# Transformer block with expert-choice experts: new order of gathers, ranking steps and first expert products at the handover

## What was changed

- Top-k, second half: 17 of its steps (not 24) run in slots 58 to 63 (not 61 to 63, eight each), five of them in slots 58 to 60 and twelve in slots 61 to 63. The other 30 run three to an expert group in groups 0 to 9 (not four to a group in 0 to 5); the conversion `rows` is in group 10, ahead of its `down` steps, and `rowst` at the start of group 11 (not 6).
- The seven early gathers are in slots 55, 56, 57, 59, 60, 61, 62; the gather of group 7 comes behind the last attention output.
- In the expert part gathers of groups below 16 are issued eight groups ahead, those from 16 on five groups ahead: none in groups 8 to 10, and the last in group 26 (not 23).
- The first w1 split and the `pick` of group 0 are earlier, in slot 61. `h` of group 0 has its third tile in place 6 of slot 63 (behind the last attention sums, not ahead of them), and the `pick` of group 1 is in slot 63. The four `h` tiles of group 1 are interleaved with the last `yt` and `o` steps. SyncE loads the weights of visit 1 at slot 63.
- SyncE, not GpSimd, waits at the end for the scatters to land.

```diff
--- before.py
+++ after.py
@@ -86,10 +86,9 @@
 
 RANK_PLACES = [2, 7]
 RANK_FIRST = 29
-FETCH_PLACES = (0, 2, 4, 6)
-FETCH_FIRST = NG - PICKS - 1
-RANK_ENDS = {61: (1, 2, 3, 4, 6, 7, 8, 9), 62: (1, 2, 3, 4, 6, 7, 8, 9), 63: (1, 2, 3, 4, 6, 7, 8, 9)}
-RANK_LATE = 24
+FETCHES = {55: (0, 2, 4, 6), 56: (0, 2, 4, 6), 57: (0, 2, 4, 6), 59: (0, 2, 4, 6), 60: (0, 2, 4, 6), 61: (0, 2, 4, 6), 62: (0, 2, 4, 6)}
+RANK_ENDS = {58: (8,), 59: (4, 8), 60: (4, 8), 61: (1, 3, 5, 7, 9), 62: (1, 3, 5, 7, 9), 63: (3, 5)}
+RANK_LATE = 17
 
 
 def routing_steps(G):
@@ -118,8 +117,8 @@
     if NG - G == 5:
         out += [(0, ("w_load", 0, 0))]
     out += [(t, ("moe", step, 0)) for t, step in MOE_EARLY.get(G, ())]
-    if 0 <= G - FETCH_FIRST < PICKS - 1:
-        out += [(t, ("fetch", G - FETCH_FIRST, m)) for m, t in enumerate(FETCH_PLACES)]
+    if G in FETCHES:
+        out += [(t, ("fetch", list(FETCHES).index(G), m)) for m, t in enumerate(FETCHES[G])]
     return out
 
 
@@ -148,20 +147,19 @@
 
 
 MOE_EARLY = {
-    61: ((3, ("w", 0, 0)), (6, ("w_low", 0, 0))),
-    62: ((1, ("w", 0, 1)), (4, ("w_low", 0, 1)), (6, ("pick", 0, 0)), (7, ("pick", 0, 1))),
-    63: ((0, ("h", 0, 0)), (0, ("h", 0, 1)), (1, ("h", 0, 2)), (8, ("h", 0, 3)))}
+    61: ((1, ("w", 0, 0)), (3, ("w_low", 0, 0)), (8, ("pick", 0, 0)), (9, ("pick", 0, 1))),
+    62: ((1, ("w", 0, 1)), (4, ("w_low", 0, 1))),
+    63: ((0, ("w_early", 1, 0)), (0, ("w_early", 1, 1)), (0, ("h", 0, 0)), (0, ("h", 0, 1)), (6, ("h", 0, 2)), (8, ("h", 0, 3)), (9, ("pick", 1, 0)), (9, ("pick", 1, 1)))}
 
 
 def epilogue_steps():
 
     moe = lambda steps: [("moe", step, 0) for step in steps]
-    picks = [("pick", 1, dt) for dt in range(DT)]
-    placed = {step for places in MOE_EARLY.values() for _, step in places} | set(picks)
+    placed = {step for places in MOE_EARLY.values() for _, step in places} | set([("gather", FETCHED, 0)] + [("h", 1, ft) for ft in range(FT)])
     left = [s for body in range(E) for s in expert_steps(body) if s not in placed]
-    return [("xadd", B - 1, 0), ("yt", B - 1, 0)] + [("fetch", PICKS - 1, j) for j in range(GB4)] \
-        + [("gather", 0, 0), ("gather", 1, 0), ("yt", B - 1, 1)] + moe(picks) \
-        + [("o", B - 1, tt) for tt in range(TT)] + moe(left)
+    return [("yt", B - 1, 0), ("gather", 0, 0), ("gather", 1, 0), ("yt", B - 1, 1), ("moe", ("h", 1, 0), 0), ("xadd", B - 1, 0)] \
+        + [("o", B - 1, 0), ("moe", ("h", 1, 1), 0), ("o", B - 1, 1), ("moe", ("h", 1, 2), 0), ("o", B - 1, 2)] \
+        + [("moe", ("h", 1, 3), 0), ("o", B - 1, 3)] + [("moe", ("gather", FETCHED, 0), 0)] + moe(left)
 
 
 def pair_steps(i):
@@ -403,7 +401,7 @@
             attention = Attention(
                 pv_ready, scoret_ready, score_done, exp_done, yraw_done, shared_done,
                 filled_so_far[0:2])
-            sp_moe, pool_moe, pool_end, act_moe, dve_moe, pe_moe = experts(
+            sp_moe, pool_moe, results_landed, act_moe, dve_moe, pe_moe = experts(
                 nc, sem, ident, banks, moe, xn_dram, out_rows, room, attention)
 
             FIRST, PER_PAIR = UN * 3, UN * GB * 2
@@ -519,6 +517,7 @@
                                 sp.dma_start(moe.w_raw[w], moe.w_view[w][0]).then_inc(moe.w_in[w], 16)
 
                 program(sp, steps)
+                results_landed(sp)
 
             @block.gpsimd
             def _(pool):
@@ -594,7 +593,6 @@
                                                     ALU.add).then_inc(xres_done, 1)
 
                 program(pool, steps)
-                pool_end(pool)
 
             @block.scalar
             def _(act):
@@ -1080,7 +1078,9 @@
                 program(pe, steps)
 
 
-RANK_GROUPS = 6
+RANK_GROUPS = 11
+AHEAD = (8, 5)
+FETCHED = len(FETCHES)
 
 
 def expert_steps(body):
@@ -1097,15 +1097,13 @@
             out += [("w", v + 1, 0), ("w_low", v + 1, 0)]
         if n + 1 < EG * E:
             out += [("pick", n + 1, dt) for dt in range(DT)]
-        if n + PICKS < EG * E:
-            out.append(("gather", n + PICKS, 0))
+        out += [("gather", n + lead, 0) for half, lead in enumerate(AHEAD)
+                if FETCHED <= n + lead < EG * E and (n + lead) // (VISITS // 2 * PER_VISIT) == half]
         if n + 2 < EG * E:
             out.append(("select", n + 2, 0))
-        out += [("rank", n, 0)] * (n < RANK_GROUPS)
+        out += [("rank", n, 0)] * (n < RANK_GROUPS - 1) + [("rows", 1, 0)] * (n == RANK_GROUPS - 1)
         for j in range(GB4 // 2):
-            out += [("down", n - 1, j)] * (n >= 1) + [("rank", n, 1)] * (n < RANK_GROUPS and j == 0)
-        if n == RANK_GROUPS - 1:
-            out.append(("rows", 1, 0))
+            out += [("down", n - 1, j)] * (n >= 1) + [("rank", n, j + 1)] * (n < RANK_GROUPS - 1)
         if not second and v >= 1:
             out += [("w", v, 1), ("w_low", v, 1)]
     return out + [("down", n, j) for j in range(GB4 // 2) if body == E - 1]
@@ -1174,7 +1172,7 @@
     rank_step, rows_ready, rows_in, gates_in = sem("rank_step"), sem("rows_ready"), sem("rows_in"), sem("gates_in")
 
     def sp_step(sp, kind, n, k):
-        if kind == "w" and n >= 1:
+        if kind == ("w" if n >= 2 else "w_early") and n >= 1:
             sp.wait_ge(w_done[k], n)
             sp.dma_start(moe.w_raw[k], moe.w_view[k][n % E]).then_inc(w_in[k], 16)
 
@@ -1183,7 +1181,8 @@
         if kind == "gather":
             if n == EG * E // 2:
                 pool.wait_ge(rows_in, 1)
-            pool.wait_ge(pick_ready, DT * (n - PICKS + 1))
+            if n >= PICKS:
+                pool.wait_ge(pick_ready, DT * (n - PICKS + 1))
             for j in range(GB4):
                 gather(nc, moe, xn_dram, n, j)
         elif kind == "down":
@@ -1201,9 +1200,9 @@
                     out_offset=bass.IndirectOffsetOnAxis(ap=moe.rows[:, first + j, e:e + 1], axis=0),
                     in_=mixed[grp][:, j, :], in_offset=None, compute_op=ALU.add).then_inc(added[grp], 16)
 
-    def pool_end(pool):
+    def results_landed(sp):
         for g in range(EG):
-            pool.wait_ge(added[g], 16 * GB4 * E)
+            sp.wait_ge(added[g], 16 * GB4 * E)
 
     def act_step(act, kind, n, k):
         if kind == "w":
@@ -1232,11 +1231,11 @@
                 dve.wait_ge(gates_in, 1)
             select(nc, moe, n)
         elif kind == "rank":
-            for m in (RANK_LATE + 4 * n + 2 * k, RANK_LATE + 4 * n + 2 * k + 1):
-                if m < RANK_OPS:
-                    if m > RANK_LATE:
-                        dve.wait_ge(rank_step, m - RANK_LATE)
-                    rank(nc, moe, m).then_inc(rank_step, 1)
+            m = RANK_LATE + 3 * n + k
+            if m < RANK_OPS:
+                if m > RANK_LATE:
+                    dve.wait_ge(rank_step, m - RANK_LATE)
+                rank(nc, moe, m).then_inc(rank_step, 1)
         elif kind == "rows":
             dve.wait_ge(rank_step, RANK_OPS - RANK_LATE)
             nc.vector.tensor_copy(moe.top_row[:], moe.top_at[:]).then_inc(rank_step, 1)
@@ -1334,7 +1333,7 @@
                     last = nc.tensor.matmul(DOWN[k][:, D * t:D * t + D], a, b, start=m == 0, stop=m == len(todo_mm) - 1)
             last.then_inc(down_ready, 1)
 
-    return sp_step, pool_step, pool_end, act_step, dve_step, pe_step
+    return sp_step, pool_step, results_landed, act_step, dve_step, pe_step
 
 
 _INS = ["L0_attn_hidden_states", "L0_attn_q_a", "L0_attn_q_b", "L0_attn_k_a", "L0_attn_k_b", "L0_attn_v_w",
```

## The program it belongs to

```python
# x: (16, 512, 256) f32; 16 heads of 16; 8 experts of width 512, capacity k = 512 * 2 // 8 = 128
xn = layernorm(x)
att = softmax(causal(q @ k.T / 4))              # q, k: low-rank projections of xn, per head
y = (att @ v) @ o_w.T + o_b
probs = softmax(einsum('bsd,ed->bse', xn, choice_w))
G, I = top_k(swapaxes(probs, -1, -2), 128)      # each expert takes its 128 best tokens of each batch
x_in = take_along_axis(xn, I)                   # gather
h = silu(einsum('bekd,edf->bekf', x_in, w1))
x_mlp = einsum('bekf,efd->bekd', h, w2)
out = x + y + zeros.at[b_idx, I].add(G[..., None] * x_mlp)   # scatter-add
```

## Baseline

| What | Value |
|---|---|
| Time, median of 3 runs | 1193.69 us (1191.64 to 1194.41) |
| Profiled execution: time, span | 1191.25 us, 1189.5 us |
| Busy over the span: TensorE, VectorE, ScalarE, GpSimd | 1129.0 (95%), 993.2 (83%), 672.7 (57%), 706.2 (59%) us |
| Mean granted TensorE clock | 0.984 |
| TensorE busy in 900 to 1150 us | 250 of 250 us |
| GpSimd busy in 900 to 1150 us | 205.9 of 250 us |
| First product of expert group 6, of expert group 31 | at 853.38 us, at 1155.99 us |
| Last scatter: issued at, runs | 1178.68 us, 1.55 us |

### Profiler output for the unedited kernel

How to read it: one execution, slowest core, us unless ns; L and a number is a source line. 1 busy time by engine, 2 the same in 40 slices (tenths; PEclk the granted TensorE clock), 3 DMA queues, 4 the chain that set the end, 5 groups by cost and what they waited for, 6 DMA issues and landing times. The chain is left out here.

```text
span 1189.5 us, 26372 instructions
## 1 busy us (share of the span) xinstructions
PE 1129.0 (95%) x8558; PEld 812.0 (68%) x8558; DVE 993.2 (83%) x3396; ACT 672.7 (57%) x1334; POOL 706.2 (59%) x1021
## 2 busy tenths in 40 slices
PE   7799999999999999999999998889999999999994
PEld 5456666666566565565665664468899999899994
DVE  5889999989999999999999977889867676777762
ACT  4368778667677667677677665723334233333330
POOL 1335445445445445445445477738888888888884
PEclk9899999999999999999999998999999999999997
DMA  8633454354354253353353353245666656666663
GB/s 167 168 104 88 117 140 113 110 151 114 90 147 127 77 147 106 98 150 105 101 144 107 110 156 115 70 124 107 115 115 130 131 115 115 122 125 131 104 88 45
DMA packets 140380, 139.43 MB, mean 117 GB/s; under 512 B 24908, under 2 KB 132052, under 8 KB 140244
## 3 DMA queue, kind: packets, MB, share of 16 engines
q1 hardware_dynamic: 109540, 102.07, 30.6%
q0 software_dynamic: 24576, 33.57, 17.1%
q10 hardware_dynamic: 6128, 2.11, 0.8%
HBM read 53.22 MB, written 33.55 MB: 73 GB/s over the span
## 5 line engine op out<-in xcount | busy, mean ns | idle before, releaser
L848 DVE CUSTOM_DVE_ANT_0 junk<-bank,rowmask 128x256 bf16<-128x256 f32 (+3 forms) x1024 | 443.6, 483 | 24.0 <-PE bank L1012 19.0
L698 ACT ACTIVATE probs<-bank 128x512 f32<-128x512 f32 x640 | 359.7, 598 | 87.0 <-PE bank L1035 68.0
L585 POOL TENSOR_SCALAR_AFFINE_SELECT probs<-probs 128x256 f32<-128x256 f32 (+1 forms) x640 | 228.6, 366 | 290.0 <-ACT probs L698 283.5
L1035 PE MATMUL bank<-qstk,kstk 98*128 98x256 bf16 (+3 forms) x1024 | 249.0, 305 | 6.2 <-DMA qstk<-maxrow 3.0
L1012 PE MATMUL bank<-kstk,qstk 96*128 96x256 bf16 (+3 forms) x1024 | 247.6, 304 | 5.2 <-DVE rowmax L848 4.3
L1199 POOL DMA_INDIRECT out_rows<-mixed,rows x128 | 211.9, 1656 | 55.1 <-issue 36.6
L1223 ACT ACTIVATE hid<-bank 128x512 f32<-128x512 f32 x128 | 76.3, 598 | 167.1 <-PE bank L1316 139.5
L1057 PE MATMUL bank<-probs,vaug 128*32 128x512 f32 (+3 forms) x2048 | 162.5, 441 | 2.5 <-POOL probs L585 2.5
L1035 PEld LDWEIGHTS bank<-qstk,kstk 98*128 98x128 bf16 x1024 | 79.9, 98 | 113.7 <-issue 43.5
L1334 PE MATMUL bank<-w_hi,hid_hi 128*128 128x256 f32 x512 | 147.3, 288 | 0.0
L1334 PE MATMUL bank<-w_hi,hid_lo 128*128 128x256 f32 x512 | 144.9, 283 | 0.0
(11 more groups left out here) (157 smaller groups left out, 2112.5 us busy)
## 6 DMA issues: line engine op xcount, KB each, us to landing
qstk<-qk_part SPq DMA_DIRECT2D x192, 128.0 KB, 2.5
kstk<-qk_part SPq DMA_DIRECT2D x186, 128.0 KB, 2.8
qstk<-in_L_ffn_w SPq DMA_DIRECT2D x32, 512.0 KB
xln<-in_L_attn_hidden_states SPq DMA_DIRECT2D x16, 512.0 KB, 5.0
xn_rows<-xn SPq DMA_DIRECT2D x16, 512.0 KB, 2.9
xres<-in_L_attn_hidden_states SPq DMA_DIRECT2D x16, 512.0 KB
out_rows<-xres SPq DMA_DIRECT2D x16, 512.0 KB
out_rows<-mixed,rows POOLq DMA_INDIRECT x128
```

The source lines that it names most:

```text
L585: nc.gpsimd.affine_select(out=block, in_=block, compare_op=ALU.is_ge, fill=0.0, base=0, pattern=[[0, len(cols)], [1, P]], channel_multipli ...
L698: nc.scalar.activation(probs[n % 2][:, 512 * k:512 * k + 512], SCORET[k % 2][:], ACT.Exp, scale=SCALE).then_inc(exp_done, 1)
L848: last = nc.vector.tensor_tensor_reduce(out=junk[k % 2][:, col:col + width], in0=SCORE[score_bank(UN * n + k)][:, col:col + width], in1=ro ...
L1035: last = nc.tensor.matmul(SCORET[k % 2][:, col:col + width], kstk[b % 2][0:KS + SHIFT, GH * g + h, P * j:P * j + P], qstk[b % 2][0:KS + SH ...
```

## On the chip

New time over old: 0.9904, so faster.

The changed kernel takes 1179.91 us (median of four runs, 1177.3 to 1181.81) against 1192.66 us (1188.8 to 1194.41, four runs) for the one before: ratio 0.9904, 95% interval 0.9879 to 0.9929, so 11.4 us less by the ratio.

The account below looks back on a forecast made before the run. The prediction took TensorE's queue order to bound the kernel, provided GpSimd keeps up. Its terms, 1.75 + 1.7 + 1.4 + 0.8 + 0.9 + 0.3 - 1.0 - 0.5, summed to 5.35 us off: 1188.3 us, range 1183.5 to 1192.5.

Parts of the forecast that it names:

- The ranking result is awaited for 1.75 us at 853 us: Expert groups: with `rows` in group 10 and `rowst` at 11 the result is ready early, 1.75 us off.
- The first product waits 1.72 us for its operand: First `h`: its 1.72 us wait for pt_lo goes, as its `pick` now lies in slot 61; 1.7 us off.
- The 2.92 us wait ahead of the last transpose takes one tile, 1.4 us: Ahead of the last ytr: the third `h` tile moves into the 2.92 us wait, about 1.4 us off.
- The wait for the low part of the attention output, 2.13 us, shrinks by 0.8: Wait for yt_lo: `h` of group 1 fills it but must await its own pt_lo; 0.8 us off.
- Twelve fewer ranking steps in slots 61 to 63 may give a little back: Slots 61 to 63: twelve fewer ranking steps may give a little back; no size in the sum.
- Fewer gaps let the clock stay up, 0.9 us: TensorE's clock, 0.83 in the window looked at, should drop for a shorter time; 0.9 us off.
- Five ranking steps in slots 58 to 60 cost 1 us: VectorE-bound slots 58 to 60: five ranking steps placed there cost about 1 us.
- SyncE's wait at the end is worth 0.3 us: End of the kernel: the final wait on SyncE takes about 0.3 us off.
- GpSimd's backlog uses up its spare time, 0.5 us: GpSimd in the expert groups: its spare 3.5 us at group 30 is about used up; 0.5 us lost.
- The slow outcome of 1200 us: Sixteen gather groups lose 2.2 us each, GpSimd reaches the last scatters about 13 us late; chance of slower 0.07.

## Review

### Why the prediction had the side right and the size wrong

The change made the kernel faster, as forecast, but by 11.4 us (ratio 0.9904, interval 0.9879 to 0.9929) and not by 5.35.

**The main cause is the ranking moved out of the handover from attention to experts.** With the old ranking put back into the changed kernel, all else as changed, the ratio to the kernel before was 0.9965 (0.9941 to 0.9989): about a third of the gain is left. (On the same chip the changed kernel, with only the final wait put back, had 0.9892.) The new ranking alone (with the gathers' new leads), in the kernel before, gave 0.9942 (0.9922 to 0.9961), 6.9 us. The prediction had priced it at 1.75 us for one wait, less 1 us in slots 58 to 60: 0.75 us.

By the traces, twelve fewer steps of 0.68 us on VectorE in the last three attention slots are the larger part. With only the old placing of these steps put back, TensorE waited 2.82 us for the normalised attention output and 2.26 us for the low part of the gathered rows, the clock granted was 0.63 and 0.85 in the two windows of 10 us at that place, and the stretch from the last-but-one attention transpose to the third expert group took 36.2 us instead of 29.5. That is one trace, of the slowest of seven executions; with the whole old ranking back the stretch took 35.4 us.

The prediction's steps, one by one:

- *The ranking result is awaited for 1.75 us at 853 us; that goes.* Right: the ten groups around it took 123.3 us before and 121.5 after. With the old ranking put back it was worth 3.5 us, as the clock also fell behind the wait.
- *The first product waits 1.72 us for its operand; that goes.* Right. It is gone after, and 1.71 us with the old order of the products put back.
- *The 2.92 us wait ahead of the last transpose takes one tile, 1.4 us.* The wait is gone after, but the reading was wrong. It was 0.81 us in both runs that had the old order with the new ranking, so most of it was not there to be filled. And the moved tile uncovered a wait of 1.14 us for GpSimd's masks. What ended the other 2.1 us in the kernel before isn't named in its trace: the record of the attention sums ends at 777.30 us and ScalarE's copy of them starts at 779.48, where it follows by 0.07 us with the new ranking alone. Whether these 2.1 us belong to the old ranking or to that one execution stays open.
- *The wait for the low part of the attention output, 2.13 us, shrinks by 0.8.* About right: 1.10 us of waiting are left in its place. About half of it came of the ranking, as with the old order and the new ranking the wait was 1.57 us.
- *Twelve fewer ranking steps in slots 61 to 63 may give a little back.* This is the step that failed: the relief of VectorE was put at nothing, and with the new order in place it was worth 5.9 to 6.7 us of that stretch. VectorE's queue held eight ranking steps, about 5.4 us, in each of those slots. With the new ranking and the old order of the products the stretch took 31.3 us, with the old ranking and the new order 35.4, with both new 29.5, with both old 35.7. So in these traces the new order was worth 0.3 us without the new ranking and 1.8 us with it. How the ranking acts in the old order is shown less well. There the new ranking took TensorE's waits from 17.0 to 11.9 us: 1.8 us of that is the wait for the ranking result, 0.6 us that for the low part of the attention output, and most of the rest waits whose end the trace of before does not name. The wait for the first product's operand, 1.7 us, did not change.
- *Fewer gaps let the clock stay up, 0.9 us.* Mis-sized. By the windows the clock lacked 5.1 us between 720 and 790 us before and nothing after. The prediction looked at one of these windows (0.83); the two drops in slots 58 to 60 were in the same trace. The Trainium skill, "TensorE: Matmul & The Clock Gate", section "What's actually happening", says that the gate follows how busy TensorE has been, with 1.2 and 2.4 GHz as the two levels; this case's traces agree, as a pair of matmuls that took 0.63 us at a granted clock of 1.00 took 1.05 us behind the wait of 2.92 us.
- *Five ranking steps in slots 58 to 60 cost 1 us.* They cost nothing that shows: without them, in the changed kernel, the stretch took 28.5 us, with them 28.1 and 28.6 us in two traces. The stretch as a whole went from 33.7 to 28.1 us for other reasons. The early gathers had left slot 58, where GpSimd also adds the residual (2.36 us); with the gathers put back the stretch was 31.2 us, TensorE waited 1.60 us for the masks, and the sums behind took 2.51 us instead of 1.71. The other 2.5 us are a second drop of the clock and smaller waits. That drop came behind a wait of 1.61 us for a DMA. All eight traces have that wait and only two the drop, so it may be chance; no run parts it from the smaller waits.
- *SyncE's wait at the end is worth 0.3 us.* Mis-sized: with GpSimd waiting it is 9.3 us from the end of the last scatter's instruction to the end, with SyncE 6.8 us, and each value came back in every trace of its kind. That is 2.5 us. GpSimd's closing drain, 6.60 us in the view of the kernel's last line, began only after GpSimd's wait for the landing of the scatters; with SyncE waiting it ends 6.60 us behind the last scatter's instruction, and the landing costs nothing.
- *GpSimd's backlog uses up its spare time, 0.5 us.* Wrong, it cost nothing. It ran dry by 0.57 us in the groups without gathers, and before the output of group 30 it waited 3.53 us before and after. The slow outcome of 1200 us was far off.

Set against the pair of traces: 4.65 us of waits net of the slots' cost were forecast and 8.5 us measured; 0.9 us of clock and 5.1 measured; 0.3 us at the end and 2.5 measured. That is 16.1 of the 17 us between the attention transpose of group 54 and the end. The timed gain, 11.4 us, is smaller than this pair's 17 us. Likely reasons, not shown by repeated profiles: the trace of before has 1.1 us more than any other in a stretch where the kernels do not differ, the 2.1 us that nothing names, and a drop of the clock that only two of eight traces have.

### What to carry to other kernels

When the bottleneck engine waits several times at a handover, look for the queue that makes the waited-for results, and count what else stands in it: moving work that could be done later out of that queue did more (6.9 us alone, timed) than reordering the bottleneck engine around each wait (1.8 us, by two traces). The same goes for GpSimd: a gather issued ahead of its masks delayed TensorE in slot 58 before and in slot 62 after. A wait of TensorE can cost about as much again in clock behind it, and not in every execution: read the granted clock of every window of the region, not of one. Before a wait is priced from one trace, see whether it has a named cause. Let an engine other than GpSimd wait for the last DMAs; it was worth 2.5 us here.

### What the runs showed of the hardware

GpSimd closes the program with a drain of 6.60 us. In the three traces where GpSimd waits for the scatters to land, it starts behind that wait; in the five where SyncE waits, it ends 6.60 us behind the end of GpSimd's last instruction. The record of its own queue's DRAIN is 6596 ns from 1182.7 us on in the kernel before, and 12737 ns from 1167.1 us on in the changed kernel, where it begins while scatters still run.

VectorE was held up by GpSimd. In the changed kernel, VectorE and GpSimd at the residual addition:

```profile
772.75 3.37 DVE L1263 TENSOR_TENSOR hid_lo<-hid,hid_hi 128x512 fp32r<-128x512 f32 x1
```

```profile
773.20 2.37 POOL L592 TENSOR_TENSOR xres<-xres,ob_all 128x1024 f32<-128x1024 f32 x1
```

and with the early gathers put back into slots 55 to 61, where GpSimd comes to its addition (767.34 to 769.74 us) before the first of these subtractions:

```profile
770.06 0.69 DVE L1263 TENSOR_TENSOR hid_lo<-hid,hid_hi 128x512 fp32r<-128x512 f32 x1
```

The same subtraction takes 3.37 us over the addition and 0.69 us without. It took 3.37 us in all four traces in which the two overlapped so, and never over 0.8 us in the other four. GpSimd's addition was not held up (2.37 us, and 2.40 us without the overlap). On the time the overlap had little effect: the stretch from the last-but-one attention transpose to the third expert group was 29.5 us with it and 27.9 without, but 1.14 us of that is TensorE's wait for GpSimd's masks, which gathers had delayed, and only 0.44 us a wait for VectorE. The Trainium skill, "SBUF — State Buffer", section "Who interferes with whom", says that a VectorE instruction with two inputs in SBUF contends with a GpSimd instruction that reads SBUF, and that the port pair they share is an exclusive lock. The trace agrees in that the subtraction ended 0.55 us behind GpSimd's addition (776.12 and 775.57 us), so most of its work, 0.55 of the 0.69 us it takes alone, came after the addition. That VectorE's record starts 0.45 us ahead of GpSimd's and still is the one held up, the trace does not explain.
